# Moving units between engines and loading registers by fours in a convolution with routed experts

### What does this kernel compute?

```python
# x: (16, 512, 128); mod gives six rows per batch: sa, ca, ga, sb, cb, gb
h = layernorm(x) * (1 + ca) + sa
x = x + ga * attn(h)
h = layernorm(x) * (1 + cb) + sb
x = x + gb * ffn(h)
# attn: per token and head a frequency and a phase (tanh) place 32 taps; each tap
#       reads h between two tokens and is weighted by one of 64 bins of
#       kmat = h @ kernel_w.T + kernel_b; the sum goes through out_w
# ffn:  8 experts, top 2 by h @ gate_w.T, hidden = silu(h1) * h2, mixed by softmax
```

### Which lines change?

VectorE takes out the units that TensorE makes one to two tiles later, so the places of its units, and of some of TensorE's and ScalarE's, shift. The subtraction of the mean and the product with the inverse deviation move from GpSimd to ScalarE for the pairs in the loop: GpSimd computes `shift` = -mean * inverse deviation and ScalarE applies it, in eight activations of 128 x 128 for each norm of a pair (`centred`); the last second norm stays on VectorE. GpSimd pads K and takes its steps before it waits for the edges (`ends`). SyncE and TensorE load four registers with one call of the library where they called it once for each, and the tables get one entry more, so that 136 divides by four. The eight scatters of padding rows have a semaphore each, and SyncE waits for them one by one ahead of the first eight tiles. Two constants of VectorE become tiles.

```diff
             order += {(0, 6): [("out", i - 1, 1)], (3, 4): [("h2", i - 1, 0)], (3, 6): [("h2", i - 1, 1)],
                       (4, 2): [("gate", i - 1)], (5, 6): [("rank", i - 1)]}.get((r, h), [])
         if i + 1 < PAIRS:
-            order += {(2, 3): [("ht", i + 1, 0)], (2, 5): [("ht", i + 1, 1)], (3, 2): [("wave", i + 1)],
-                      (4, 5): [("ptt", i + 1, 0)], (4, 6): [("ptt", i + 1, 1)], (5, 3): [("ptt", i + 1, 2)], (5, 5): [("ptt", i + 1, 3)],
+            order += {(2, 5): [("ht", i + 1, 0)], (2, 7): [("ht", i + 1, 1)], (3, 2): [("wave", i + 1)],
+                      (4, 6): [("ptt", i + 1, 0)], (5, 1): [("ptt", i + 1, 1)], (5, 3): [("ptt", i + 1, 2)], (5, 5): [("ptt", i + 1, 3)],
                       (6, 3): [("dl", i + 1, 0)], (6, 5): [("dl", i + 1, 1)]}.get((r, h), [])
...
+        s_pads = [sem(f"pads_scattered{e}") for e in range(EXPERTS)]
...
+            spots_of = [None] * 4
+
             def slots_in(j):
 
                 s = j % XRING
-                at = sp.value_load(wherei[0:1, j:j + 1], min_val=0, max_val=EXPERTS * CAP + (SPARE - 1) * P)
+                if j < EXPERTS:
+                    sp.wait_ge(s_pads[j], 16)
+                if j % 4 == 0:
+                    spots_of[:] = nc.values_load_multi_w_load_instructions(wherei[0:1, j:j + 4], engines=(mybir.EngineType.SP,),
+                                                                           min_val=0, max_val=EXPERTS * CAP + (SPARE - 1) * P)[1]
+                at = spots_of[j % 4]
...
-            sp.wait_ge(s_pads, 16 * EXPERTS)
...
-                pool.tensor_tensor(y, y, t, ALU.mult).then_inc(s_in1 if which == 0 else s_in2, 1)
-                pool.wait_ge(s_in1 if which == 0 else s_in2, i + 1)
-
-            def normed(which, src, dst, scale, bias, first):
+                step(pool.tensor_tensor(y, y, t, ALU.mult))
+                step(pool.tensor_tensor(t, y, rows(mv[:, which, 0, 0:1], [[2, RES]]), ALU.mult))
+                pool.tensor_scalar(shift[:, which, :], t, -1.0, None, ALU.mult).then_inc(s_in1 if which == 0 else s_in2, 1)
+
+            def modulated(dst, scale, bias, half):
 
                 n = RES // 2
-                for r in range(first, first + n):
-                    ins = pool.tensor_scalar(dst[:, r, :], src[:, r * C:r * C + C], mv[:, which, r, 0:1], rstd[:, which, r:r + 1], ALU.subtract, ALU.mult)
-                step(ins)
-                part = dst[:, first:first + n, :]
+                part = dst[:, n * half:n * half + n, :]
                 step(pool.tensor_tensor(part, part, rows(scale, [[0, n], [1, C]]), ALU.mult))
                 return pool.tensor_tensor(part, part, rows(bias, [[0, n], [1, C]]), ALU.add)
 
             def first_norm(i, half):
 
-                if half == 0:
-                    pool.wait_ge(s_m1, 32 * (i + 1))
-                    pool.wait_ge(s_at, UNIT["ht", i - 1, 1] + 1)
-                    pool.wait_ge(s_hst, 16 * i)
-                last = normed(0, xc[:, i % 3, :], hx, mb1[:, 1, :], mb1[:, 0, :], half * (RES // 2))
+                pool.wait_ge(s_c1, 2 * i - 1 + half)
+                pool.wait_ge(s_m1, 32 * (i + 1))
+                last = modulated(hx, mb1[:, 1, :], mb1[:, 0, :], half)
                 if half:
                     last.then_inc(s_h, 1)
 
             def second_norm(i, half):
 
-                if half == 0:
-                    if i:
-                        pool.wait_ge(s_scat, 16 * TOP * RES * i)
-                    else:
-                        pool.wait_ge(s_spare, 16 * SPARE)
-                last = normed(1, xo[:, :, :].rearrange("p r c -> p (r c)"), hrow[:, 0, :, 0:C], mb[:, 4, :], mb[:, 3, :], half * (RES // 2))
+                pool.wait_ge(s_c2, 2 * i + half + 1)
+                last = modulated(hrow[:, 0, :, 0:C], mb[:, 4, :], mb[:, 3, :], half)
...
                     R = RES * i + r
-                    ends(R)
                     if r == 0 and i >= 2:
                         scattered(i - 2, 6)
                         scattered(i - 2, 7)
                     if r == 1 and i:
                         new_x(last, 1)
+                    if r == 2 and i:
+                        polished(1, last)
+                    if r == 3 and more:
+                        h_steps(i + 1)
+                    if r == 4 and more:
+                        params(i + 1)
                     if r == 7:
                         new_x(i, 0)
                     if R + 2 < NR:
                         padded(R + 2)
                         steps(R + 2)
+                    ends(R)
                     if r == 0:
                         grid(i)
                         if more:
                             polished(0, i + 1)
-                            first_norm(i + 1, 0)
                     if r == 1 and more:
+                        first_norm(i + 1, 0)
                         first_norm(i + 1, 1)
                     if r == 2 and i:
-                        polished(1, last)
                         second_norm(last, 0)
                         second_norm(last, 1)
-                    if r == 3:
-                        if more:
-                            h_steps(i + 1)
-                        if i:
-                            rows_kept(last)
-                        if more:
-                            params(i + 1)
+                    if r == 3 and i:
+                        rows_kept(last)
...
-                                        in_=zrow[:, e, :], in_offset=None).then_inc(s_pads, 16)
+                                        in_=zrow[:, e, :], in_offset=None).then_inc(s_pads[e], 16)
...
+            def centred(which, i, half):
+                if half == 0:
+                    act.wait_ge(s_in2 if which else s_in1, i + 1)
+                    if which and i:
+                        act.wait_ge(s_scat, 16 * TOP * RES * i)
+                    elif which:
+                        act.wait_ge(s_spare, 16 * SPARE)
+                    else:
+                        act.wait_ge(s_at, UNIT["ht", i - 1, 1] + 1)
+                        act.wait_ge(s_hst, 16 * i)
+                for r in range(4 * half, 4 * half + 4):
+                    src = xo[:, r, :] if which else xc[:, i % 3, r * C:r * C + C]
+                    dst = hrow[:, 0, r, 0:C] if which else hx[:, r, :]
+                    last = act.activation(dst, src, ACT.Identity, bias=shift[:, which, r:r + 1], scale=rstd[:, which, r:r + 1])
+                last.then_inc(s_c2 if which else s_c1, 1)
...
+                    if (r, h) == (2, 2):
+                        centred(1, last, 0)
+                    if (r, h) == (2, 4):
+                        centred(1, last, 1)
...
+                    if (r, h) == (1, 2):
+                        centred(0, i + 1, 0)
+                    if (r, h) == (1, 4):
+                        centred(0, i + 1, 1)
...
-                if (j + 2) % 4 == 0:
-                    for n in range(j + 2, min(j + 6, SLOT_TILES)):
-                        experts[n % 8] = pe.value_load(whichi[0:1, n:n + 1], min_val=0, max_val=EXPERTS - 1)
+                if (j + 2) % 4 == 0 and j + 2 < SLOT_TILES:
+                    n = (j + 2) % 8
+                    experts[n:n + 4] = nc.values_load_multi_w_load_instructions(whichi[0:1, j + 2:j + 6], engines=(mybir.EngineType.PE,),
+                                                                                min_val=0, max_val=EXPERTS - 1)[1]
...
-                nc.vector.tensor_scalar(var[:, which, :], rows(mv[:, which, 0, 1:2], [[2, RES]]), EPS, None, ALU.add).then_inc(done, 1)
+                nc.vector.tensor_tensor(var[:, which, :], rows(mv[:, which, 0, 1:2], [[2, RES]]), tiny[:, :], ALU.add).then_inc(done, 1)
...
-                link(nc.vector.tensor_scalar(f, f, half, MIN_FREQ + half, ALU.mult, ALU.add))
+                link(nc.vector.scalar_tensor_tensor(f, f, half, middle[:, :], ALU.mult, ALU.add))
...
-                if h == 2 and R + 2 < NR:
+                if h == 3 and R + 2 < NR:
                     binned(R + 2)
-                if h == 4 and R + 1 < NR:
+                if h == 5 and R + 1 < NR:
                     edge_terms(R + 1)
                 if more:
                     if (r, h) == (0, 1):
                         first_spread(i + 1, 1)
                     if (r, h) == (0, 5):
                         deviation(0, s_rs1)
-                    if (r, h) == (3, 3):
+                    if (r, h) == (3, 5):
                         waves(i + 1)
-                    if (r, h) == (3, 6):
+                    if (r, h) == (4, 0):
                         periods(i + 1)
                 if i:
-                    if (r, h) == (0, 7):
+                    if (r, h) == (1, 1):
                         scaled(last, 1)
-                    if (r, h) == (1, 3):
+                    if (r, h) == (1, 4):
                         second_spread(last, 1)
-                    if (r, h) == (1, 5):
+                    if (r, h) == (1, 6):
```

(80 more changed lines are left out.)

### Where does the old version spend its time?

The page is one execution under the profiler, slowest core; times in us unless marked ns, Lnnn a source line. Parts: engine busy times, 40 slices in busy tenths (PEclk is TensorE's granted clock), DMA queues, the critical chain, the costliest instruction groups (busy, mean ns, idle before and its releaser), DMA issues.

```text
span 1599.5 us, 35021 instructions
## 1 busy us (share of the span) xinstructions
PE 1205.0 (75%) x11189; PEld 790.3 (49%) x11339; DVE 1034.0 (65%) x2314; ACT 894.0 (56%) x1793; POOL 835.6 (52%) x1008
## 2 busy tenths in 40 slices
PE   0688988878878888888788788888851687887850
PEld 0355555545545655555555555555531355555530
DVE  2478887678868777887878788777743233333326
ACT  0467776657656675766667676666630244444430
POOL 3363286369357835855783595536245344444430
PEclk7699999999999998999999999999875799999995
DMA  5345344334543442443354344433330252222227
GB/s 168 111 133 143 108 119 129 108 97 133 138 108 112 134 124 83 139 133 115 99 153 114 101 123 130 111 112 96 107 109 32 59 165 62 64 61 61 61 89 262
DMA packets 208737, 180.23 MB, mean 113 GB/s; under 512 B 147632, under 2 KB 177200, under 8 KB 208176
## 3 DMA queue, kind: packets, MB, share of 16 engines
q1 hardware_dynamic: 199888, 160.07, 34.8%
q0 software_dynamic: 8672, 17.92, 3.5%
HBM read 95.81 MB, written 82.12 MB: 111 GB/s over the span
## 4 chain that ended last, share of the span: by engine, by line
PE 49%; issue 18%; DVE 11%; ACT 9%; POOL 6%; DMA 3%; another core or an unknown queue 3%; SPq 1%; DVEq 0%; ACTq 0%; POOLq 0%
PE ps L941 10%; PE ps L1084 7%; ACT att L742 5%; PE ps L961 5%; PE ps L933 4%; DVE aw L1245 4%; PE ps L898 3%; PE ps L1099 3%; PE ps L930 3%; PE ps L948 3%; DVE dq L1235 3%; PE ps L980 2%; ACT ee L734 2%; PE ps L1091 2%
## 5 line engine op out<-in xcount | busy, mean ns | idle before, releaser
L734 ACT ACTIVATE ee<-ps,f 128x512 f32<-128x512 f32 x512 | 354.4, 692 | 295.4 <-PE ps L933 255.7
L1235 DVE SCALAR_TENSOR_TENSOR dq<-ps,ee 128x512 int32<-128x512 f32 x512 | 352.0, 688 | 107.3 <-ACT ee L734 58.1
L1245 DVE TENSOR_TENSOR aw<-dq,ks 128x520 f32<-128x520 int32 x512 | 400.3, 782 | 2.4 <-DMA ks<-k_scratch 2.4
L941 PE MATMUL ps<-ident,aw 128*128 128x128 f32 x2048 | 328.8, 285 | 36.6 <-ACT att L742 21.5
L941 PEld LDWEIGHTS ps<-ident,aw 128*128 128x128 f32 x2048 | 245.0, 145 | 208.0 <-DVE aw L1245 119.4
L742 ACT ACTIVATE att<-ps 128x512 f32<-128x512 f32 x512 | 308.2, 602 | 17.0 <-PE ps L941 13.1
L680 POOL DMA_INDIRECT y_scratch<-aw,idu x135 | 129.1, 956 | 176.6 <-ACT aw L830 172.0
L933 PE MATMUL ps<-cp,ptt 128*128 128x512 bf16 x512 | 200.9, 392 | 21.0 <-issue 14.8
L930 PE MATMUL ps<-cn,ptt 128*128 128x512 bf16 x362 | 144.5, 399 | 55.9 <-DVE dq L1235 49.3
L600 POOL TENSOR_SCALAR ka<-kn 128x8 f32<-128x8 f32 x64 | 24.0, 375 | 274.5 <-DMA ka<-e_scratch 274.5
L817 ACT ACTIVATE ee<-ps 128x256 f32<-128x256 f32 x135 | 51.9, 384 | 194.4 <-PE ps L1084 189.0
(11 more groups left out here) (171 smaller groups left out, 1840.3 us busy)
## 6 DMA issues: line engine op xcount, KB each, us to landing
k_scratch<-kn SPq DMA_DIRECT2D x64, 512.0 KB, 2.8
ka<-e_scratch SPq DMA_DIRECT2D x64, 512.0 KB
ks<-k_scratch SPq DMA_DIRECT2D x128, 130.0 KB
e_scratch<-kr SPq DMA_DIRECT2D x128, 126.0 KB
dl<-slot_scratch SPq DMA_DIRECT2D x135, 65.0 KB, 1.8
att<-y_scratch SPq DMA_DIRECT2D x16, 512.0 KB, 5.3
xc<-in_x SPq DMA_DIRECT2D x8, 512.0 KB, 5.8
h_scratch<-hx SPq DMA_DIRECT2D x8, 512.0 KB, 5.2
```

The costliest lines, as they stand in the source:

```text
L734: act.activation(ee[:, T % 2, :], ps_p[T % 2][:, :], ACT.Relu, scale=f27[:, i % 2, r, h:h + 1]).then_inc(s_e, 1)
L941: last = nc.tensor.transpose(bank[:, j * P:j * P + P], aw[:, T % RING, o:o + P], ident[:, :])
L1235: nc.vector.scalar_tensor_tensor(dq[:, T % 2, o:o + 512], ps_n[T % 2][:, :], SCALE, ee[:, T % 2, :], ALU.mult, ALU.add).then_inc(s_dq, 1)
L1245: nc.vector.tensor_tensor(aw[:, T % RING, :].rearrange("p (g k) -> p g k", k=8), dq[:, T % 2, :].rearrange("p (g k) -> p g k", k=8), rows( ...
```

### How long did it take before?

| what | before |
| --- | --- |
| median of three runs | 1601.02 us (1599.92 to 1602.99) |
| the profiled execution: its time, its span | 1601.58 us, 1599.5 us |
| busy share of the span: PE, DVE, ACT, POOL | 75%, 65%, 56%, 52% |
| convolution loop, 40 to 1150 us: PE, DVE, ACT, POOL busy | 925.93, 858.66, 733.56, 648.80 us |
| granted TensorE clock in that stretch | 0.95 |
| routing, 1150 to 1250 us: PE, DVE, ACT, POOL busy | 34.17, 39.95, 18.82, 43.06 us |
| experts, 1250 to 1560 us: PE, DVE, ACT, POOL busy | 241.12, 99.15, 139.22, 129.12 us |
| chain that ended last, by engine | PE 49%, issue 18%, DVE 11%, ACT 9%, POOL 6% |

### What did the forecast say?

Each stage has its own bound: TensorE paces the experts, SyncE's wait for padding scatters lies ahead of them, engines wait for one another in the loop. 42 + 8 + 16 = 66 us, so 1535 us; range 1500 to 1562 us.

### Did it help?

New time over old: 1.0512, so slower.

The changed kernel takes 1684.91 us (median of ten runs), the kernel before 1601.12 us beside it: 1.0512 times as long, 95% interval 1.0484 to 1.0539. Two of the ten, at 1711.89 and 5058.41 us, were slow executions and are left out of the ratio. The profiled execution, one more, took 1675.47 us, its span is 1673.7 us.

A forecast was written before the change was run, and what follows sets the result against it.

The forecast's parts named there:

- The first two terms: Expert stage, 42 us gained by register loads of four; between routing and experts, 8 us gained by waiting singly for padding scatters.
- the third: Convolution loop: 16 us net gain, from less waiting between engines in a tile's ring, against new ScalarE work.
- Later taking of units: Convolution loop: VectorE waits 51.9 us for output units, ready two tiles later; only part returns, as VectorE has 250 us slack.
- Padding ahead of the end terms: Convolution loop: padding K ahead of the wait for the edges frees the next stores sooner; no size of its own.
- Centring on ScalarE: Convolution loop, counted against the gain: 112 activations at 0.37 us each, 41 us on ScalarE, busy for 734 us.
- The other side that was named: Loop: ScalarE waits for GpSimd, 10 us for each of seven pairs; register load costs as four; about 1640 us; slower 0.04.
- Registers by fours: Expert stage: one load costs a quarter to half of four; 34 groups save 36 to 54 us, taken as 42.
- Pads awaited singly: Between routing and experts: the first tile needs only the first of eight padding scatters, 8.84 us apart; gain 8 us.

### Why was the prediction wrong?

The prediction was 1535 us, of 42 us gained in the expert stage, 8 ahead of it and 16 in the convolution loop. The kernel took 1684.91 us. The first two terms came out as gains, 36 and 3 us; the sign of the third was wrong, and it was the large one: by the profiles the loop went from 1115.0 to 1228.8 us. The 16 us were named as a net figure, without a sum of their own.

**Main cause.** Three moves inside the loop, each meant to take a wait or work away, together cost 128 us: with the register loads and the single waits for the pads alone the kernel took 0.9709 of the time before (47 us less), with the loop's moves added 1.0512. Put back alone in the changed kernel, the unit places give 86 us, GpSimd's order 56 us and the centring 46 us. The places are thus the largest part, and 51 of their 86 us come back with just two places, those at which VectorE takes out the output units. The sum of the three, 188 us, exceeds the loss, because the late places make the other two dearer: GpSimd's order and the centring together cost 42 us without the late places and 95 us beside them, and the late places alone cost 33. It shows most in rounds 6 and 7, the last two of a pair's eight rounds 0 to 7. They took 38.8 us a pair with none of the moves, 37.2 with the late places alone, 40.5 with GpSimd's order and the centring, 47.7 with the late places and GpSimd's order, and 49.2 with all three. In rounds 0 to 2 nothing of the kind is seen: the centring adds 5.5 us a pair beside the late places alone and 5.7 beside both other moves.

**Later taking of units.** The prediction read VectorE's 51.9 us of waiting for output units as time of which part comes back if the units are taken two tiles later, when they are ready. That step failed. The unit sits in one of two banks that TensorE fills in turn, and the second unit behind it, half of the same round's edges, needs the bank. Taken late, it makes TensorE wait (36.3 us in 15 waits that weren't there before); in the waits of the trace ScalarE stands behind TensorE (2.04 us behind one such wait of 2.00), and GpSimd, which adds the same product to x, waits 96.3 us where it waited 14.0. What VectorE's own wait had cost was not measured; VectorE had 250 us of slack, as the prediction itself said. So the wait moved from an engine with slack to TensorE, which every tile passes three times. Without the other two moves, the late places still cost 33 us. TensorE's wait is not the whole account, though: with the late places alone it is 42.8 us, and rounds 6 and 7 are no longer than without them. There it costs only together with the stops told next, and why the two work on one another was not shown.

**Padding ahead of the end terms.** The prediction counted it as a gain, since the next stores go out sooner. That step failed too. GpSimd's wait for the edges did fall, from 265.4 to 16.7 us, but its wait for K grew from 107.0 to 438.5: it only stood elsewhere. The old wait for the edges had also parted GpSimd's scatters. Now ten come in a row at the turn of a pair, beside six in a row earlier in the pair, and in each of the two stretches ScalarE stands still for 6 to 10 us. With the order put back these stops fell from 100.7 to 20.0 us and the time by 56 us. The row of ten is not the whole account, for the stop in the stretch of six, which the order doesn't part, also fell, from between 6.0 and 6.4 us to between 2.3 and 2.9. What ScalarE waits for in them is TensorE: in the trace's record of semaphores none of TensorE's rises from 661.45 to 672.02 us in one such stretch, and ScalarE goes on at 672.08, 0.02 us behind the semaphore of its product. What holds TensorE was not found. With only the unit places put back in the changed kernel the ten scatters in a row are still there, ScalarE still stands 82.5 us in such waits, and rounds 6 and 7 take 40.5 us; so the stops hurt mainly beside the late places. That last point rests on round lengths from one profile of each kernel.

**Centring on ScalarE.** The prediction named 41 us of new work against an engine busy for 734 of 1,110 us, and didn't say how much of it stands in its 16 us net gain; for a gain to be left, much of it had to vanish in ScalarE's slack. It did not: the new work was 46.2 us busy, and put back alone it gave 46 us of time. ScalarE stands twice in the chain of every tile, and rounds 0 to 2 grew by 5.7 us a pair, where the new work is 6.6. No run adds the centring alone to the kernel before. Its mean of 0.50 us from one SBUF tile to another exceeds the 0.37 us of the row that the prediction priced it by, which reads PSUM. The Trainium skill, "Perfetto Trace Analysis", "DVE / Act Engine Instruction", says that such operations on SBUF carry a fixed extra cost for each instruction; by 500 against 367 ns the trace agrees in direction. GpSimd's 117 us of `tensor_scalar`, which the move took away, had cost nothing that shows: with them back the kernel got faster.

**The other side that was named.** The prediction's strongest way to a slower kernel had ScalarE stop in `centred` for GpSimd. It came out slower, but not so: the idle time ahead of these activations is 0.0 us.

**Registers by fours.** Right in kind, and at the low end of its 36 to 54 us. A group of four tiles lost about 2.1 us to four loads and now loses 1.1 us to one; from the first tile to the last the experts took 36.2 us less, against 42 forecast.

**Pads awaited singly.** Right in kind, wrong in size: 12.7 us from the first padding scatter to SyncE's first load became 9.9, a gain of 2.8 and not 8 us. The wait for the first pad did end early, but SyncE's load of four registers and its range checks stand ahead of its first DMA: from 1351.81 us, when the load began, to 1359.32.

### What carries over to other kernels?

A wait of an engine with slack need not be a cost; before a consumer is moved later, look at who wants the buffer back and how many units of the filling order lie between. Work that is moved onto an engine in the chain of every tile can cost its full busy time in the rounds where it stands, however low that engine's share over the whole span: here 46 us for 46.2. Changes that are each judged alone can make one another dearer: put back one at a time they returned 188 us of a loss of 128, and the late places, 33 us alone, gave 86 back beside the other two.

### What did the runs show of the hardware that was not expected?

TensorE delivers nothing for long stretches of GpSimd's scatters (in 11 of 12 such stretches of the changed kernel's loop none of its semaphores is recorded for 7.0 to 10.6 us), and ScalarE stops behind it, 9.84 us ahead of one activation. The profile's waits call the releaser remote, since TensorE's product is recorded as long done (662.99 us) when its semaphore rises (672.06). TensorE's granted clock speaks for a real standstill as well: it is 1.00 up to 666 us and 0.50 from 667 us on, between the two semaphores at 661.45 and 672.02. No load of code ended it: no packet of the queues for instructions moved from 660 to 675 us. The stops are not new: before, ScalarE had 43.2 us of them in `ee` and `dl`. In most of these bursts in all eight profiles the stop comes where SyncE's stores of the edges go out within about 1.6 us of the first scatter (661.35 after 659.73), and is short or missing where they go out 2.4 us behind it or later (783.28 after 780.79); that is a coincidence seen, not a cause shown. The Trainium skill, "SBUF — State Buffer", "Who interferes with whom", says that PE and ACT never wait on anyone for their ports; no run here shows which port or queue, if any, held TensorE.

After such a stop TensorE is slow for a while. In 643 to 648 us, behind 5.62 us of idle time, its granted clock was 0.50 (1.2 GHz) and the 32 products of the output unit took 3.71 us; in 690 to 695 us the clock was 1.00 (2.4 GHz) and the like 32 products took 1.95 us. So the first of the two output units of a pair, which late taking makes wait, is also made slowly: in seven of eight pairs it took 3.3 us or more, and before in three of eight. The four stretches (busy us of PE, PEld, DVE, ACT, POOL, then granted clock, DMA share, GB/s):

```profile
650.00:666.00 16.00, 12.80 (x137) 7.97 (x140) 10.63 (x20) 8.45 (x16) 8.86 (x11) 1.00 0.22 67
667.00:680.00 13.00, 5.06 (x19) 3.51 (x20) 4.51 (x10) 5.31 (x9) 4.02 (x5) 0.50 0.36 88
643.00:648.00 5.00, 4.49 (x35) 3.72 (x36) 1.30 (x2) 1.43 (x3) 0.00 (x0) 0.50 0.41 112
690.00:695.00 5.00, 3.96 (x43) 2.81 (x42) 3.62 (x7) 2.42 (x4) 2.87 (x7) 1.00 0.56 135
```
